# Layer 0 of a graph network: count products added by VectorE straight out of PSUM, and every other quad without gathered relation rows

## The diff under test

VectorE no longer adds a staged copy in one instruction of 128x832 bf16: it adds the two PSUM banks of a product to the ring, in two instructions of 448 and 384 columns. ScalarE's copies and the buffers `staged` are gone, and product i now waits until VectorE has added product i-1. In quads with an even number no relation rows are gathered, and TensorE selects those of all four chunks; in quads with an odd number chunk 0 is gathered as before. ScalarE and VectorE make one-hot matrices of the types for four chunks (512 columns) in even quads and for three (384) in odd ones. The products and the adds of a quad are spread over three places of a slot, with one-hot matrices made three products ahead. Some small buffers lie elsewhere.

```diff
-STAGES = 4
-POOL_REL = ((0,),)
+POOL_REL = ((), (0,))
...
-                quad = [i for i in range(ND if first else 0) if i * NG // ND == position // 2]
-                return quad[-1:] if position % 2 else quad[:-1]
+                quad = [i for i in range(ND if first else 0) if i * NG // ND == position // 3]
+                return quad[position % 3:position % 3 + 1]
...
+            def hots_of(g):
+
+                at = (GC - len(POOL_REL[0])) * P if g % 2 else 0
+                return at, at + (GC - len(POOL_REL[g % 2])) * P
...
# ScalarE
-                        def stage_count(i):
-
-                            act.wait_ge(s_count, i + 1)
-                            if i >= STAGES:
-                                act.wait_ge(s_counted, i - STAGES + 1)
-                            for h, (lo, hi) in enumerate(halves):
-                                last = act.copy(staged[:, i % STAGES, lo:hi, :].rearrange("p t w -> p (t w)"),
-                                                bank[2 + h][:, 0:(hi - lo) * KEY_W])
-                            last.then_inc(s_staged, 1)
...
                                 evacuate(s)
-                                for i in counts_at(2 * s - 1):
-                                    stage_count(i)
                                 if s + 2 < NG:
                                     type_offs(s + 2)
-                                for i in counts_at(2 * s):
-                                    stage_count(i)
...
# VectorE
+                        def next_hots(i):
+
+                            if i + COUNT_HOTS < ND:
+                                count_hots(i + COUNT_HOTS)
+
...
-                            dve.wait_ge(s_staged, i + 1)
+                            dve.wait_ge(s_count, i + 1)
                             if i:
                                 dve.wait_ge(s_counted, i)
-                            cols = count_ring[:, :, bass.ds(at_col, KEY_W)]
-                            dve.tensor_tensor(cols, cols, staged[:, i % STAGES, :, :], ALU.add).then_inc(s_counted, 1)
+                            for h, (lo, hi) in enumerate(halves):
+                                cols = count_ring[:, lo:hi, bass.ds(at_col, KEY_W)]
+                                product = bank[2 + h][:, 0:(hi - lo) * KEY_W].rearrange("p (t w) -> p t w", w=KEY_W)
+                                last = dve.tensor_tensor(cols, cols, product, ALU.add)
+                            last.then_inc(s_counted, 1)
...
                                     message(s, 1)
-                                for i in counts_at(2 * s - 2):
+                                for i in counts_at(3 * s):
                                     count_add(i)
                                 for b in at(s, 3):
                                     give(b)
-                                for i in counts_at(2 * s + 2):
-                                    count_hots(i)
+                                for i in counts_at(3 * s):
+                                    next_hots(i)
                                 if s < NG:
                                     message(s, 2)
+                                for i in counts_at(3 * s + 1):
+                                    count_add(i)
+                                    next_hots(i)
                                 if s < NG:
                                     message(s, 3)
                                     window_hots(s)
                                 for b in at(s, 1):
                                     take(b)
+                                for i in counts_at(3 * s + 2):
+                                    count_add(i)
+                                    next_hots(i)
                                 if s + 2 < NG:
                                     type_last(s + 2)
-                                for i in counts_at(2 * s - 1):
-                                    count_add(i)
-                                for i in counts_at(2 * s + 3):
-                                    count_hots(i)
...
# TensorE
                             pe.wait_ge(s_count_hot, i + 1)
                             if i:
-                                pe.wait_ge(s_staged, i)
+                                pe.wait_ge(s_counted, i)
...
                                     relation(s, 0)
-                                for i in counts_at(2 * s):
+                                for i in counts_at(3 * s):
                                     count_product(i)
                                 if s < NG:
                                     relation(s, 1)
+                                for i in counts_at(3 * s + 1):
+                                    count_product(i)
                                 for w in turned_at(s):
                                     turn_window(w, picked)
                                     windows_turned = w + 1
                                 for b in at(s, 2):
                                     turn(b)
                                 if s < NG:
                                     relation(s, 2)
-                                for i in counts_at(2 * s + 1):
+                                for i in counts_at(3 * s + 2):
                                     count_product(i)
+                                if s < NG:
+                                    relation(s, 3)
                                 if 1 <= s <= NG:
                                     sums(s - 1)
```

More of the change, by code:

```diff
@@ L171, in gnn_program @@
         seg_w = {"seg_ring": SEG_RING + WIDE, "types_i": TYPES * made_w, "vT": 2 * D,
-                 "staged": STAGES * KEYS // 2, "lo_hot": COUNT_HOTS * P // 2, "key_hot": COUNT_HOTS * KEYS // 2}
+                 "lo_hot": COUNT_HOTS * P // 2, "key_hot": COUNT_HOTS * KEYS // 2}
         WORK1 = 5
@@ L205, in gnn_program @@
         ddst = sb("ddst", [P, NB])
-        s_sum = sb("s_sum", [P, NB])
+        s_sum = dst_f[:, EB * P - NB:EB * P]
+        assert EB * P >= 2 * (D + 2) + 6 * NB + 12
         small = sb("small", [P, 8])
@@ L1362, in lsem @@
                     return layer_sems[-1]
-                stats = sb(f"fstats{k}", [P, 2, 6], F32, tmp)
                 spare = dst_f[:, 2 * (D + 2):]
+                stats = spare[:, 5 * NB:5 * NB + 12].rearrange("p (r f) -> p r f", r=2)
                 mv = spare[:, 0:2 * NB].rearrange("p (b f) -> p b f", f=2)
@@ L1386, in one_round_layer @@
                     type_off = lent_rows("type_off", RP, fast_w).bitcast(F16).rearrange("p (k e) -> p k e", k=ACT_HOTS)
-                    type_hot = sb("ftype_hot", [RP, 2, RK, made_w], F32R, tmp)
+                    type_hot = sb("ftype_hot", [RP, RK, (2 * GC - sum(map(len, POOL_REL))) * P], F32R, tmp)
+                    assert len(POOL_REL) == 2
                     s_type_off = lsem("s_type_off")
@@ L1404, in one_round_layer @@
                         assert reached < 0 or start[order.index(min(reached, NB - 1))] + 1 < last_quad(w) + TURN
-                    staged = lent_seg("staged").bitcast(BF16).rearrange("p (r t w) -> p r t w", r=STAGES, t=TPW)
                     seg_ring = lent_seg("seg_ring", 2)
                     ring_at = base_cur[0:1, :].bitcast(I32)
-                    s_count_hot, s_count, s_staged, s_counted, s_zeroed, s_type_last = (
-                        lsem(n) for n in ("s_count_hot", "s_count", "s_staged", "s_counted", "s_zeroed", "s_type_last"))
+                    s_count_hot, s_count, s_counted, s_zeroed, s_type_last = (
+                        lsem(n) for n in ("s_count_hot", "s_count", "s_counted", "s_zeroed", "s_type_last"))
                     s_count_out = [lsem(f"s_count_out{i}") for i in range(LAPS)]
@@ L1558, in _ @@
                             if first:
-                                for i in counts_at(2 * s - 4) + counts_at(2 * s - 3):
+                                for i in [i for third in range(3) for i in counts_at(3 * (s - 1) + third)]:
                                     for k in stores_behind(i):
@@ L1612, in type_hots @@
                                 for kk in range(ACT_HOTS):
-                                    last = act.activation(type_hot[:, g % 2, kk, 0:n], type_off[:, kk, 0:n], ACT.Relu,
+                                    at = hots_of(g)[0]
+                                    last = act.activation(type_hot[:, kk, at:at + n], type_off[:, kk, 0:n], ACT.Relu,
                                                           bias=ones[0:RP, 0:1], scale=-1.0)
@@ L1770, in type_last @@
                             for kk in range(ACT_HOTS, RK):
-                                last = dve.tensor_scalar(type_hot[:, g % 2, kk, 0:n], types_i[:, g % TYPES, 0:n],
+                                at = hots_of(g)[0]
+                                last = dve.tensor_scalar(type_hot[:, kk, at:at + n], types_i[:, g % TYPES, 0:n],
                                                          type_id[:, kk:kk + 1], None, ALU.is_equal)
@@ L1913, in _ @@
                         if first:
```

(5 more changed lines are left out.)

## The program it belongs to

```python
x, src, dst, edge_type_500 = inputs           # x (6250, 256); edges (100000,), sorted by dst
h_src = h[src];  r_uv = relation_emb[edge_type]             # rows gathered for each edge
m = clifford_linear(h_src * r_uv, msg_w, msg_b) * sigmoid(r_uv @ gate_w.T + gate_b)
m = m * max(deg_src[src] * deg_dst[dst], 1) ** -0.5
h_agg = segment_sum(m, dst)
x = layernorm(x + clifford_linear(h + h_agg, upd_w, upd_b))
# layers 1 to 3 on the same edges, each (relu after the first two)
mean = segment_sum(h[src], dst) / max(deg, 1)
h = mean @ Wl.T + bl + h @ Wr.T
x = layernorm(x + h)
```

## Where the time went without the edit

| What | Value |
| --- | --- |
| time, median of 3 runs | 3450.23 us |
| profiled execution, its own time | 3450.82 us |
| profiled execution, span | 3448.4 us |
| TensorE busy | 2984.8 us, 87% of the span |
| VectorE busy | 2497.6 us, 72% |
| ScalarE busy | 2339.6 us, 68% |
| GpSimd busy | 2143.0 us, 62% |

### Profiler output for the unedited kernel

One profiled execution on the slowest core, in us unless ns is written; L12 is line 12 of the kernel. 1 busy time (PEld: TensorE's weight loads), 2 busy tenths in 40 slices (PEclk: granted clock), 3 DMA queues, 4 the chain that ended last, 5 costly groups with the idle time before them and its releaser, 6 DMA issues. The chain is left out here.

```text
span 3448.4 us, 55957 instructions
## 1 busy us (share of the span) xinstructions
PE 2984.8 (87%) x17027; PEld 2546.7 (74%) x17027; DVE 2497.6 (72%) x5700; ACT 2339.6 (68%) x4157; POOL 2143.0 (62%) x1993
## 2 busy tenths in 40 slices
PE   5558888888888888888699999879999969999985
PEld 4447777777777777777588888768888857888774
DVE  7868888888888888888566565646666655666676
ACT  1057777777777777777388787668887838777761
POOL 6267777777777777777265555656556556555551
PEclk6579999999999999999799999989999989999997
DMA  4255555556555555556476555476566547566542
GB/s 132 80 132 159 159 157 162 155 149 165 149 157 159 159 157 156 162 155 166 145 248 188 188 185 177 139 241 201 181 184 193 167 141 251 191 197 195 183 140 76
DMA packets 345442, 575.72 MB, mean 167 GB/s; under 512 B 44709, under 2 KB 242678, under 8 KB 345142
## 3 DMA queue, kind: packets, MB, share of 16 engines
q1 hardware_dynamic: 249753, 316.82, 29.4%
q0 software_dynamic: 91872, 252.80, 26.1%
q10 hardware_dynamic: 3517, 2.48, 0.3%
HBM read 487.13 MB, written 84.78 MB: 166 GB/s over the span
## 5 line engine op out<-in xcount | busy, mean ns | idle before, releaser
L1485 POOL DMA_INDIRECT rows_arena<-table_h,src_idx x936 | 997.3, 1066 | 735.2 <-DVE row_pairs L1827 390.8
L2055 PE MATMUL bank<-wide_counts,h_pairs 128*128 128x512 f32 (+1 forms) x4704 | 1059.6, 381 | 66.1 <-ACT wide_counts L1635 46.2
L1485 POOL DMA_INDIRECT rows_arena<-table_scaled_x,src_idx x782 | 874.2, 1118 | 372.8 <-issue 252.6
L2055 PEld LDWEIGHTS bank<-wide_counts,h_pairs 128*128 128x128 f32 x4704 | 843.0, 191 | 226.4 <-issue 71.1
L1992 PE MATMUL bank<-rel_pairs,ftype_hot 125*128 125x258 f32 x4688 | 726.2, 303 | 50.8 <-DVE ftype_hot L1771 50.8
L1992 PEld LDWEIGHTS bank<-rel_pairs,ftype_hot 125*128 125x128 f32 x4688 | 635.4, 195 | 83.5 <-ACT ftype_hot L1613 50.9
L1835 DVE TENSOR_TENSOR h_pairs<-rows_arena,h_pairs 128x512 fp32r<-128x512 f32 x600 | 400.1, 683 | 408.7 <-ACT h_pairs L1632 406.1
L1635 ACT CAST wide_counts<-rows_arena 128x1024 fp32r<-128x1024 bf16 (+1 forms) x600 | 634.8, 1058 | 23.2 <-DMA rows_arena<-edge_counts 22.8
L1656 ACT CAST rows_arena<-bank 128x448 bf16<-128x448 f32 (+1 forms) x940 | 427.4, 507 | 220.7 <-DVE fcount L1815 121.9
L1632 ACT CAST h_pairs<-rows_arena 128x512 fp32r<-128x512 f32 x600 | 367.7, 613 | 290.6 <-PE bank L2055 243.9
L1613 ACT ACTIVATE ftype_hot<-rows_arena,ones 125x384 fp32r<-125x384 f16 x588 | 318.6, 607 | 132.9 <-PE bank L1992 132.0
(11 more groups left out here) (186 smaller groups left out, 3100.4 us busy)
## 6 DMA issues: line engine op xcount, KB each, us to landing
rows_arena<-edge_counts SPq DMA_DIRECT2D x273, 512.0 KB, 3.8
edge_counts<-fcount SPq DMA_DIRECT2D x60, 832.0 KB
rows_arena<-in_edge_type_dram SPq DMA_DIRECT2D x195, 187.5 KB
rows_arena<-table_h SPq DMA_DIRECT2D x36, 512.0 KB, 7.4
rows_arena<-table_h,src_idx POOLq DMA_INDIRECT x936, 3.7
rows_arena<-table_scaled_x,src_idx POOLq DMA_INDIRECT x782
table_h<-chunk_info SPq DMA_DIRECT2D x96, 128.0 KB, 4.1
rows_arena<-edge_counts SPq DMA_DIRECT2D x39, 256.0 KB, 2.9
```

The costliest lines, as they stand in the source:

```text
L1485: pool.indirect_dma_start(out=rows[:, g % ring, c, :], out_offset=None, in_=table[:, :], in_offset=bass.IndirectOffsetOnAxis(ap=src_idx[:, ...
L2055: last = pe.matmul(bank[2 + h][:, 0:cols_of(w)], h_pairs[:, v % HALVES, part, b % HALF, h * P:(h + 1) * P], wide_counts[:, v % HALVES, b % ...
```

## A guess before measuring

In layer 0, in-order engines waiting for one another set the pace; VectorE's about 8.1 us a quad and half-hidden TensorE idling give 8.45, 0.9 above today's, times 196 quads 175 us: 3625 us, between 3530 and 3715.

## On the chip

New time over old: 1.1903, so slower.

| | before | after |
| --- | --- | --- |
| median | 3448.61 us (8 runs) | 4100.27 us (8 runs, 4097.54 to 4113.92) |
| ratio, 95% interval | | 1.1903 (1.1885 to 1.192) |
| profiled execution, its own time | 3450.82 us | 4106.18 us |
| span | 3448.4 us | 4103.7 us |

What follows compares the result with a forecast made beforehand.

Steps and rivals of the forecast that it cites:

- The load of TensorE: Layer 0, TensorE: half a chunk of eight relation matmuls added, 0.62 us a quad, hence about 7.2 us.
- The saved gathers: Layer 0, GpSimd: half of the relation gathers taken away, 0.66 us a quad.
- The load of VectorE: Layer 0, VectorE: adds from PSUM of 0.61 and 0.55 us replace 0.59; 7.7 us a quad, about 8.1 with gaps.
- The handoff: Layer 0: TensorE idles for a message and two adds, 1.5 us, before relation product 2 in even quads; half hidden.
- Loads as if they hid one another: Layer 0's period: VectorE's about 8.1 us a quad plus half-hidden TensorE idling, near 8.45 us.
- The strongest way to the other side: Layer 0: VectorE's 1.15 us idle absorbs the adds, 7.48 us a quad, ending at 3434 us; chance of faster 0.09.

## Looking back

### Why the prediction had the direction but a quarter of the size

**The main cause.** The kernel lost 652 us mainly because each count product now waits on TensorE until VectorE has added the one before it, while every other quad of four chunks no longer has a chunk with gathered relation rows. Such a chunk spares TensorE eight relation matmuls and keeps it a relation product ahead of VectorE. With the wait alone removed (VectorE adding a constant of the same cost) the kernel took 3636 us in place of 4100: 465 us of the 652. With the gathers put back in every quad and the wait kept it took 3728 us; with both taken back, 3642 us. So the wait costs 86 us where the gathers are kept and 465 where every other quad lacks them. The other 187 us are about what VectorE's longer adds cost: they alone, put into the kernel before, brought it to 3632 us, 183 us more.

In time of one quad (layer 0 has 196) the change went from 7.56 to 10.91 us, and putting the gathers back gave 8.97. Of these 1.94 us, TensorE's idle time makes 0.85 and its busy time 1.09. By an estimate from the 0.155 to 0.178 us that a relation matmul takes, the four that are spared make 0.6 to 0.7 of the 1.09, and the better granted clock (0.93 against 0.86) the rest. So the lost lead, the additional matmuls and the clock share the 372 us; no run takes the lead away without adding the matmuls.

How the two engines hold each other is seen in the timeline of the changed kernel (start us, duration us, engine, line). First an even quad, where all four chunks need a relation product (L1996). VectorE's messages (L1749, the product of a chunk's two rows) wait for TensorE, then TensorE's count product (L2045) waits 2.08 us for the add (L1815) behind them, and then the next message waits again:

```profile
896.79 1.27 PE L1996 MATMUL bank<-rel_pairs,ftype_hot 125*128 125x258 f32 x8
896.86 0.43 DVE L1749 TENSOR_TENSOR rows_arena<-bank,rows_arena 128x257 f32<-128x257 f32 x1 [1.96 <-PE bank L1996]
...
898.11 0.43 DVE L1749 TENSOR_TENSOR rows_arena<-bank,rows_arena 128x257 f32<-128x257 f32 x1 [0.49 <-PE bank L1996]
898.91 1.08 DVE L1815 TENSOR_TENSOR fcount<-fcount,bank 128x448 f32 x2 [0.38 <-issue]
...
900.14 0.51 PE L2045 MATMUL bank<-rows_arena 128*128 128x448 bf16 x2 [2.08 <-DVE fcount L1815]
...
901.64 0.43 DVE L1749 TENSOR_TENSOR rows_arena<-bank,rows_arena 128x257 f32<-128x257 f32 x1 [1.02 <-PE bank L1996]
```

Then the odd quad behind it, whose chunk 0 is gathered, so that its first message needs nothing of TensorE:

```profile
905.36 1.27 PE L1996 MATMUL bank<-rel_pairs,ftype_hot 125*128 125x258 f32 x8
905.65 0.48 DVE L1874 SCALAR_TENSOR_TENSOR rows_arena<-rows_arena,ddst 128x256 f32<-128x256 f32 x1
...
906.74 0.41 DVE L1749 TENSOR_TENSOR rows_arena<-rows_arena 128x257 f32<-128x257 f32 x1
...
907.07 0.41 DVE L1749 TENSOR_TENSOR rows_arena<-bank,rows_arena 128x257 f32<-128x257 f32 x1
907.41 1.07 DVE L1804 TENSOR_SCALAR fcount<-fcount 128x3328 bf16<-128x3328 bf16 x1
...
909.33 1.09 DVE L1815 TENSOR_TENSOR fcount<-fcount,bank 128x448 f32 x2 [0.84 <-DVE fcount L1804]
...
910.56 0.85 PE L2045 MATMUL bank<-rows_arena 128*128 128x448 bf16 x2 [3.92 <-DVE fcount L1815]
```

TensorE ends a relation product at 906.63, but the count product that is next in its list waits 3.92 us for an add. VectorE is still busy with node work, two messages and the clearing of a strip of the ring of counts (L1804), and adds only at 909.33 to 910.42. Having a chunk ahead does not hide this stand. In all, VectorE waits for relation products 160 us in 1000, 153 of them in even quads. In the kernel before the product waited for ScalarE's copy, which VectorE could read late, from one of four buffers; that slack is what the change removed.

**Point by point.**

- *The load of TensorE, 0.62 us a quad more.* Nearly right in itself: with the relation part alone, put into the kernel before, TensorE was busy 7.14 us a quad in place of 6.58. That run took 115 us more, so the work came onto the period in full. The saved gathers, 0.66 us a quad on GpSimd, brought nothing visible, as GpSimd then waited 1.86 us a quad for VectorE to free its buffers.
- *The load of VectorE.* Sizes right, effect somewhat short. Adds of 0.61 and 0.55 us were forecast, and they take 0.619 and 0.546. VectorE was put at 7.7 us a quad and has 7.87. The period from this load alone was put at about 8.1 us; with the longer adds alone in the kernel before it was 8.49. The Trainium skill, "VectorE: DVE Perf Modes", section "The perf-mode tier table (the rule you actually need)", puts tensor_tensor on bf16 in SBUF at 2x and with any PSUM operand at 1x. The trace agrees: 832 columns took 588 ns from SBUF in bf16, 448 columns took 619 from PSUM. An fp32 constant in SBUF as the operand took as long as PSUM, 618 ns.
- *The handoff.* This is the step that failed. The mechanism was named (product i waits for an add behind message 1, which waits for a relation product), but the stand (TensorE's idle time before a count product) was put at one message and two adds, 1.5 us, once in an even quad, and most of it was to hide in odd quads, where TensorE is a chunk ahead. The trace shows 129 stands in 91.6 quads, of 2.0 us in the mean and up to 5.3, 2.85 us a quad. With each stand put to its quad by counting the products (product i belongs to quad 196 i / 470), that is about 3.6 us in an even quad and still 2.1 in an odd one, so the lead hides less than half; and in even quads the third product stood too, 19 of 19 times for 2.4 us in the mean, which the forecast left out. A stand does not end after the instructions named in the forecast; it ends when VectorE has worked through all that is ahead of the add, and in even quads VectorE is also late because it was itself kept waiting. With the adds, and the one-hot matrices made behind them, one message earlier in VectorE's list the kernel took 3798 us, 302 us less.
- *Loads as if they hid one another.* The prediction took the larger load with its gaps, 8.1 us a quad, and added 0.35 for the stands: 8.45. With no product waiting for an add it is 8.53, so the loads alone already fill the forecast; that it is so near 8.45 is chance. The wait then adds 2.38 us in place of 0.35, as the two engines work partly by turns, and it is 10.91.
- *TensorE's clock, not in the prediction at all.* The same instructions kept TensorE busy 8.06 us a quad in the changed kernel and 7.39 with the wait removed; the mean granted clock was 0.86 and 0.95. That is 0.67 us a quad, a consequence of the stands which the sum had no term for. By an estimate it is up to 130 us of the whole (0.67 times 196), if all of it came onto the period, which no run shows.
- *The strongest way to the other side*, that VectorE's idle time absorbs the adds (3434 us), is refuted by the kernel before with the longer adds alone: 3632 us.

What stays open: how much of the 86 us that the wait costs with gathers in every quad could be hidden by another order, and what a second pair of PSUM banks for the products would give. All eight banks are in use, and it wasn't tried.

### What to carry to other kernels

When a change removes a buffer between two in-order engines, don't price the new wait by the instructions named in it: it lasts for all that the other engine has ahead of the release, and when each of the two also waits for the other, their work goes from side by side to by turns. Look for what gives one of them a lead (here one chunk in four that needed no relation matmul), since a change that takes the lead away and adds work in the same step can multiply the cost: 86 us became 465. A lead does not hide the wait by itself, either: TensorE still stood 2.1 us in the quads that had it. If the direct read is wanted, put the release as early in the other engine's list as its input allows; here one place earlier was worth 302 us.

### What the runs showed of the hardware

The stands cost twice, since the granted TensorE clock fell behind long ones. From 500 to 1500 us it fell 51 times in the changed kernel and 12 times in the kernel before. The stretches of the changed kernel around the stand of 3.92 us above (busy us of PE, PEld, DVE, ACT, POOL, then the granted clock):

```profile
899.00:906.00 7.00, 5.86 (x41) 5.43 (x42) 5.42 (x13) 3.38 (x7) 2.37 (x3) 1.00 0.24 72
906.00:910.00 4.00, 0.63 (x6) 0.42 (x4) 3.15 (x9) 0.29 (x1) 3.09 (x4) 1.00 0.50 119
910.00:912.00 2.00, 1.44 (x6) 1.06 (x7) 1.71 (x5) 0.00 (x0) 0.42 (x1) 0.50 0.42 125
912.00:913.00 1.00, 1.00 (x7) 1.00 (x6) 1.00 (x4) 0.37 (x1) 0.00 (x0) 0.50 0.00 0
913.00:916.00 3.00, 3.00 (x17) 2.64 (x17) 1.54 (x4) 1.96 (x4) 1.30 (x1) 0.93 0.00 0
```

TensorE was busy 0.63 of 4 us, and from 910 to 913 the granted clock is 0.50, the level of 1.2 GHz; the eight relation matmuls in it took 1.78 us in place of 1.32:

```profile
912.13 1.78 PE L1996 MATMUL bank<-rel_pairs,ftype_hot 125*128 125x258 f32 x8
```

The Trainium skill, "TensorE: Matmul & The Clock Gate", section "What's actually happening", says that the throttled state is the default and that activity releases it; by that rule work behind a long stand starts at the lower clock, and the trace agrees for this stand. Over the two stretches inside layer 0 it shows as 178 ns for a relation matmul (457.2 us for 2566) against 155 ns before (443.7 us for 2864).
